# A macaron block's end by 128-query tiles in float32, with first-tile values placed among gate/up blocks, and an opening without GpSimd low parts

## The chip, the cores and the metric

One Trainium2 chip, 8 cores, one program on all of them with different data. The metric is the device time in microseconds of the slowest core. Engines: TensorE (PE; PEld are its weight loads), VectorE (DVE), ScalarE (ACT), GpSimd (POOL) and SyncE (SP), which issues DMA transfers. Each runs its own list of instructions in order and waits for the others through semaphores.

## The reference

Input x has shape (2, 1024, 256), float32. Heads H = 16 of DH = 128, hidden 256, inner 1024.

```python
def ffn(x):                                   # x: normalised tokens
    x = fwht(x * SU_ug) / 64                  # Walsh-Hadamard transform over 256
    up   = x @ W_up.T   * (Wscale_ug[:1024] * 64)
    gate = x @ W_gate.T * (Wscale_ug[1024:] * 64)
    h = fwht(silu(gate) * up * SU_dp) / 64    # over 1024
    return h @ W_down.T * (Wscale_dp * 64)

def attn(x):                                  # causal, ALiBi bias, 16 heads
    q, k, v = x @ Wq.T, x @ Wk.T, x @ Wv.T
    s = clip(q k^T / sqrt(128), -1024, 1024) + mask
    return softmax(s) v, projected by Wo

x = x + 0.5 * ffn(layernorm(x))
x = x + attn(layernorm(x))
x = x + 0.5 * ffn(layernorm(x))
```

## The kernel before, in words

A core owns 256 query tokens (two tiles of 128) of one of the two rows. It computes the first feed-forward part for all 1024 tokens of its row, attention for its own queries, and the second feed-forward part (from here FFN2) for its own queries. Attention goes by four quads of four heads; a unit `u` is one group of 32 own queries by four heads, eight units to a quad. Queries are multiplied into the key weights first, so keys and values are the normalised tokens themselves: `scores`, `bias`, `exp`, `norm`, `turn` (transposes of probabilities), `mix` (probabilities times tokens, by half of the queries and chunk of 128 hidden columns), item `z` (the values: mixes times Wv), `out` (times Wo, by pair of heads).

Nearly all products are written as three: an operand is split into a high part in float32r (copied by ACT) and a low part (the remainder, subtracted by DVE or POOL), and `mm3` (lines 66 to 70) multiplies high by high, high by low, and low by high. A product of plain float32 operands needs no split. A matmul on float32r of 512, 384 or 256 columns is one record of the profile; one of plain float32 operands is two; a transpose is one.

The order of work on all engines is one list, made by `schedule()` (lines 93 to 360). Each engine walks through it and takes the steps that concern it. Steps of the list:

- The opening: `warm_up` (PE multiplies zeros, lines 1175 to 1180, four products of 512 columns in float32), `ln1_stats` and `ln1_apply` (DVE statistics, POOL power, DVE scaling, lines 460 to 511), `ln1_turn` (PE transposes, ACT and DVE apply signs, lines 517 to 543), `had1` (Hadamard product, lines 577 to 601), `ug_split` for gate/up weight blocks 0 and 1 (ACT high part, POOL low part, line 947), `ug_hi` and `ug_lo` for the others (ACT and DVE), `up_gate` (lines 603 to 616), `dn_sum`, `dn_pair`, `dn_fold` (Hadamard transform of the down weights).
- The end, after the last unit (lines 323 to 360): `out` of pairs 4 and 5 (numbered from 0) among the mixes of the last quad, all four mixes, values of pairs 6 and 7 (lines 1133 to 1153), projections `out` 6 and 7, `residual`, `ln3_stats`, dummy products (`keep_warm`, lines 1182 to 1194: 9, 4 and 4 of 512 columns), `ln3_apply`, `ln3_turn`, `had2`, and then FFN2: eight blocks of `up_gate2` and `hid_split2` for both tiles at once, with `down2` four blocks behind (LEAD).

FFN2 goes in a pipeline: PE makes gate and up (double buffers in PSUM), ACT the silu of the gate (line 623), DVE the product with up (line 630), ACT its high part (line 638), DVE its low part (line 643), PE the down product.

SP's list: initial loads, later a ring of three buffers for attention's weights (line 895; a load waits until the low part of the weight three before it is done), a reload of the folded down weights, 2 MB (line 938), stores at the end.

Of the kernel before, what the change touches and what calls it, by code (L numbers as in the profile page):

```python
# [24 lines left out]
F32 = mybir.dt.float32  # L25
# [36 lines left out]
WARM_UP = 4  # L62
LAG = 3

# [25 lines left out]
QUAD2_WEIGHTS = {4: [("k", 3)], 5: [("q", 4)], 6: [("k", 4), ("q", 5)], 8: [("k", 5)]}  # L90


def schedule():
# [40 lines left out]
    for piece in (0, 1, 2):  # L134
        add("dn_sum", piece)
# [114 lines left out]
    for u in range(HG, UNITS):  # L250
# [17 lines left out]
        if quad > 0:  # L268
# [3 lines left out]
            if g == 6:  # L272
                if quad < QUADS - 1:
                    add("out", before)
                    add("weight", "o", before + 1)
                add("item", "z", quad - 1, before + 1, None)
                add("weight", "v", before + 2)
# [33 lines left out]
        if quad == QUADS - 1 and g in (1, 2):  # L311
            weights += [("vo"[g - 1], PAIRS - 1), ("o", PAIRS - 4 + g)]
# [68 lines left out]
LATE_SLOTS = {("v", PAIRS - 1): 0, ("o", PAIRS - 1): 2, ("o", PAIRS - 3): 1, ("o", PAIRS - 2): 3}  # L381
# [30 lines left out]
def item_bank_no(*item):  # L412
# [8 lines left out]
    return 0 if item[:3] == ("z", QUADS - 1, PAIRS - 1) else 7  # L421
# [237 lines left out]

def build(nc, x, ug, dn, ws_dp, wq, wk, wv, wo, c_small, c_bias, out):  # L660
    spill = nc.dram_tensor("w_dn_spill", [P, 2 * JC * D], F32).ap()
    whole = ExitStack()
    with whole:
# [8 lines left out]
        minus_half, scrap = sb("minus_half", [P, TT]), sb("scrap", [P, TT])  # L672
        w_ug = sb("w_ug", [P, 2, JC, 2, DC, P], F32R)
        keys = sb("keys", [P, 2, DC, S], F32R)
# [5 lines left out]
        own_x = sb("own_x", [P, QT, D])  # L680
        had = sb("had", [P, 2, P], F32R)
# [12 lines left out]
        with ExitStack() as fold:  # L694
# [4 lines left out]
            ws_rows = fb("ws_rows", [P, D])  # L699
        prob = sb("prob", [P, PROBS, S])  # L700
# [22 lines left out]
        with ExitStack() as attention:  # L723
# [3 lines left out]
            p_t = fb("p_t", [P, 2, (KT + 1) * 512], F32R)  # L727
            mixed = fb("mixed", [P, 2, DC, QT * 512], F32R)
            z_t = fb("z_t", [P, 2, 2, Q], F32R)
        with ExitStack() as second:  # L730
            fb = lambda n, shape, dt=F32: second.enter_context(nc.sbuf_tensor(n, shape, dt))
            y3, out_sb = fb("y3", [P, QT, D]), fb("out_sb", [P, QT, D])
            signed2 = fb("signed2", [P, 2, DC, Q], F32R)
            ffn2 = Ffn(nc, whole, second, "ffn2", Q, bank, w_ug, w_dn2, vec)
# [10 lines left out]
        dve_ug_lo = sem("dve_ug_lo")  # L745
# [13 lines left out]
        y_out = sem("y_out")  # L759

# [16 lines left out]

        def signed2_at(w):
            return lambda c: signed2[:, w, c, :]
# [91 lines left out]
        def last_out_bank(t):  # L871
            return bank[1 + 3 * t]
# [825 lines left out]
```

## Time and profile before

| | |
|---|---|
| median of 2 runs | 291.6 us (291.46 to 291.75) |
| the profiled execution, own time | 292.03 us |
| its span, slowest core (7) | 290.2 us |
| spans of cores 0 to 7 | 289.8, 289.8, 289.1, 289.7, 289.5, 288.9, 290.1, 290.2 us |
| granted clock, mean, all cores | 0.998 to 1.0 |
| busy in the span: PE, DVE, ACT, POOL | 278.9, 183.0, 143.7, 78.7 us |

How to read it: the span is the time from the first to the last instruction of a core; about 1.8 us of an execution's time lie outside it. Matmuls are pipelined, so the duration of one in a row includes about 0.17 us of run-through that overlaps with the next one; the distance from one start to the next is what a matmul costs. A row that merges several (x8) has that once at its end. PE busy does not say that the work is of use: dummy products count.

### The profile page before, as it was taken

The page shows a single profiled execution, that of the slowest core. Times are in us where ns is not written, and L with a number is a line of the kernel's source. Part 1 is how long each engine was busy: PE and PEld are TensorE (multiplying, and loading weights), DVE is VectorE, ACT ScalarE, POOL GpSimd, SP SyncE. Part 2 cuts the span into 40 slices and gives each one's busy share as a digit, 9 for nine tenths or more (in the row PEclk, how much of TensorE's full clock was granted, in tenths as well). Part 3 has the DMA queues.
Part 4 walks back from the last instruction along what each step waited for, and adds up shares of the span by engine and source line. Part 5 has one row for each costly group of instructions (what it writes and reads, how often), then busy time and mean ns, then how long its engine had stood idle before and what let it go on. Part 6 is the DMA issues. An engine that isn't in the chain of part 4 may idle for free.

```text
span 290.2 us, 4774 instructions; the slowest of 8 cores (288.9 to 290.2 us)
## 1 busy us (share of the span) xinstructions
PE 278.9 (96%) x1749; PEld 246.1 (85%) x1749; DVE 183.0 (63%) x443; ACT 143.7 (50%) x318; POOL 78.7 (27%) x91
## 2 busy tenths in 40 slices
PE   8799999999999899999999999999999999998995
PEld 3598789788889689899899998999968999887995
DVE  3689995774436868888446687366664686126442
ACT  2466435256334276877446566245654456141441
POOL 1400002116002145682256511036562241001000
PEclk9999999999999999999999999999999999999999
DMA  6960004951100003121024300003592000000001
GB/s 175 305 211 0 1 0 184 231 148 38 36 2 0 18 34 99 53 73 37 2 72 114 106 0 2 0 0 98 148 248 54 1 2 0 0 2 0 0 2 36
DMA packets 7894, 18.40 MB, mean 63 GB/s; under 512 B 960, under 2 KB 1728, under 8 KB 7488
## 3 DMA queue, kind: packets, MB, share of 16 engines
q1 hardware_dynamic: 7728, 17.96, 21.8%
q8 instruction: 14, 0.23, 0.3%
q10 hardware_dynamic: 144, 0.14, 0.2%
q14 instruction: 8, 0.07, 0.1%
HBM read 15.48 MB, written 2.36 MB: 61 GB/s over the span
## 4 chain that ended last, share of the span: by engine, by line
PE 88%; DVE 7%; ACT 2%; issue 1%; POOL 0%; POOLq 0%; DVEq 0%; ACTq 0%
PE bank L68 25%; PE bank L70 24%; PE bank L69 24%; PE bank L1053 5%; PE bank L1180 2%; PE bank L585 1%; PE bank L1128 1%; PE bank L522 1%; PE bank L1202 1%; PE bank L1069 1%; DVE y L509 1%; DVE prob L1512 1%; DVE p_t L1527 1%; DVE q_abs L1485 1%; DVE signed L542 0%
## 5 line engine op out<-in xcount | busy, mean ns | idle before, releaser
L986 POOL TENSOR_SCALAR prob<-prob,inv_sum 128x128 f32<-128x128 f32 (+7 forms) x32 | 23.9, 747 | 83.2 <-DVE inv_sum L1614 83.1
L980 POOL TENSOR_TENSOR w_split<-w_raw,w_split 128x512 fp32r<-128x512 f32 x28 | 36.0, 1292 | 26.1 <-ACT w_split L1309 26.1
L68 PE MATMUL bank<-ffn_y_t,w_ug 128*128 128x512 f32 (+1 forms) x104 | 36.5, 351 | 0.2
L70 PE MATMUL bank<-ffn_y_t,w_ug 128*128 128x512 f32 (+1 forms) x104 | 35.6, 342 | 0.0
L69 PE MATMUL bank<-ffn_y_t,w_ug 128*128 128x512 f32 (+1 forms) x104 | 35.6, 342 | 0.0
L68 PE MATMUL bank<-keys,q_abs 128*128 128x512 f32 (+2 forms) x88 | 31.6, 359 | 0.3 <-DVE q_abs L1485 0.3
L1534 DVE TENSOR_TENSOR mixed<-bank,mixed 128x512 fp32r<-128x512 f32 x16 | 11.1, 691 | 31.6 <-ACT mixed L1363 31.6
L70 PE MATMUL bank<-keys,q_abs 128*128 128x512 f32 (+2 forms) x88 | 30.7, 349 | 0.0
L69 PE MATMUL bank<-keys,q_abs 128*128 128x512 f32 (+2 forms) x88 | 30.6, 348 | 0.0
L68 PE MATMUL bank<-p_t,value 128*128 128x512 f32 (+2 forms) x80 | 29.9, 374 | 0.2 <-DVE p_t L1527 0.2
L1355 ACT ACTIVATE p_t<-bank 128x384 fp32r<-128x384 f32 (+3 forms) x48 | 21.2, 471 | 15.7 <-PE bank L1053 15.7
L70 PE MATMUL bank<-p_t,value 128*128 128x512 f32 (+2 forms) x80 | 28.9, 361 | 0.0
L69 PE MATMUL bank<-p_t,value 128*128 128x512 f32 (+2 forms) x80 | 28.8, 360 | 0.0
L1336 ACT ACTIVATE prob<-prob,minus_max 128x128 f32<-128x128 f32 (+7 forms) x32 | 24.7, 772 | 8.3 <-DVE minus_max L1512 8.2
L1527 DVE TENSOR_TENSOR p_t<-bank,p_t 128x384 fp32r<-128x384 f32 (+3 forms) x48 | 24.0, 529 | 6.2 <-ACT p_t L1355 6.2
L1495 DVE TENSOR_SCALAR bank<-bank 128x512 f32<-128x512 f32 (+3 forms) x48 | 25.7, 556 | 0.9 <-PE bank L70 0.9
L630 DVE SCALAR_TENSOR_TENSOR ffn_hid<-bank,small,ffn_silu 128x512 f32<-128x512 f32 (+1 forms) x24 | 15.8, 660 | 13.8 <-PE bank L70 12.6
L68 PEld LDWEIGHTS bank<-ffn_y_t,w_ug 128*128 128x128 f32 x104 | 19.6, 188 | 3.4 <-DVE ffn_y_t L599 0.7
L1053 PE MATMUL bank<-small,prob 128*128 128x128 f32 x144 | 20.9, 273 | 1.0 <-DVE p_t L1527 0.7
L638 ACT ACTIVATE ffn_hid_t<-ffn_hid 128x512 fp32r<-128x512 f32 (+1 forms) x20 | 10.9, 546 | 21.9 <-DVE ffn_hid L630 21.9
L70 PEld LDWEIGHTS bank<-ffn_y_t,w_ug 128*128 128x128 f32 x104 | 19.6, 188 | 2.5
L69 PEld LDWEIGHTS bank<-ffn_y_t,w_ug 128*128 128x128 f32 x104 | 19.6, 188 | 2.4 <-issue 0.2
(140 smaller groups left out, 703.9 us busy)
## 6 DMA issues: line engine op xcount, KB each, us to landing
raw_ug<-in_ug SPq DMA_DIRECT2D x8, 256.0 KB, 10.7
w_dn_spill<-q_abs SPq DMA_DIRECT2D x1, 2048.0 KB, 9.8
w_raw<-in_wv SPq DMA_DIRECT2D x8, 256.0 KB, 3.0
w_raw<-in_wo SPq DMA_DIRECT2D x8, 256.0 KB, 2.9
q_abs<-w_dn_spill SPq DMA_DIRECT2D x1, 2048.0 KB, 10.7
w_raw<-in_wq SPq DMA_DIRECT2D x6, 256.0 KB, 2.7
w_raw<-in_wk SPq DMA_DIRECT2D x6, 256.0 KB, 2.6
xs<-in_x SPq DMA_DIRECT2D x4, 256.0 KB, 7.5
```

The costliest lines, as they stand in the source:

```text
L68: nc.tensor.matmul(out, lhs[HI], rhs[HI], start=start, stop=False, **kw)
L69: nc.tensor.matmul(out, lhs[HI], rhs[LO], start=False, stop=False, **kw)
L70: return nc.tensor.matmul(out, lhs[LO], rhs[HI], start=False, stop=stop, **kw)
L630: nc.vector.scalar_tensor_tensor(self.hid[:, n % 2, :], self.up_ps[n % 2][:, 0:self.tokens], self.vec[:, j:j + 1], self.silu[:, n % 2, :], ...
L980: nc.gpsimd.tensor_tensor(split(*a, LO), w_raw[:, n % RAW, :], split(*a, HI).bitcast(F32), ALU.subtract).then_inc(w_lo, 1)
L986: nc.gpsimd.tensor_scalar(row, row, inv_sum[:, u % KT:u % KT + 1], 1.0, ALU.mult, ALU.mult)\
L1053: last = nc.tensor.transpose(turn_bank(k)[:, i * P:(i + 1) * P], prob[:, u % PROBS, t * P:(t + 1) * P], ident[:, :])
L1336: nc.scalar.activation(row, row, ACT.Exp, scale=-1.0, bias=minus_max[:, g:g + 1], accum_out=row_sum[:, g:g + 1]).then_inc(exp_done, 1)
L1355: nc.scalar.activation(turned_place(u, n, HI)[:, tiles, :], turned[:, tiles, :], ACT.Copy)\
L1495: nc.vector.tensor_scalar(ps, ps, CLIP, -CLIP, ALU.min, ALU.max).then_inc(clip_done, 1)
L1527: nc.vector.tensor_tensor(turned_place(u, n, LO)[:, tiles, :], turned[:, tiles, :], turned_place(u, n, HI)[:, tiles, :].bitcast(F32), ALU. ...
L1534: nc.vector.tensor_tensor(mixed[:, LO, c, cols], bank[4 + c], mixed[:, HI, c, cols].bitcast(F32), ALU.subtract).then_inc(mix_lo, 1)
```

## The change

1. The opening. `WARM_UP` 4 becomes 3. The low parts of gate/up blocks 0 and 1 move from POOL to DVE (`ug_split` is replaced by `ug_hi` on ACT and `ug_lo` on DVE). Block 0's low part stands behind the scaling of the second part, block 1's behind the signs of the second part. Two of the `dn_sum` steps move ahead of `had1` of part 1.
2. Mixes of the last quad are copied to SBUF once, in plain float32 (`raw_mixed`), without low parts. Mixes of the first half stand ahead of turn 29.
3. The values of the last two pairs are made for one tile of 128 queries at a time, in float32, with Wv loaded unsplit into `raw_qk` (`last_z`). The weight steps for v 6 and v 7 go, each with a copy by ACT and a low part by POOL.
4. The two last projections go by tile (`last_out`), then residual, LayerNorm, transposes, signs and Hadamard product by tile, these in plain float32 with one copy by ACT and one by DVE instead of high and low parts. Tile 0's stand among the second half's mixes and values, tile 1's among tile 0's gate/up blocks. All `keep_warm` goes.
5. FFN2 becomes 12 calls: blocks 0 to 3 of tile 0 alone, blocks 0 to 3 of tile 1 alone, both in plain float32 with weights reloaded unsplit (1 MB, SP, at the scores of unit 16), then blocks 4 to 7 for both tiles with `mm3` as before, whose inputs are split in one step (`y_split`). Products of silu and up are split as before, down products stay `mm3`.
6. Buffers of FFN2 lie over others whose data are no longer used.

```diff
-WARM_UP = 4
+WARM_UP = 3
+ALONE = 4
+CALLS = [(n, (t,)) for t in range(QT) for n in range(ALONE)] + [(n, (0, 1)) for n in range(ALONE, JC)]
...
-    add("ug_split", 0)
+    add("ug_hi", 0)
     add("ln1_apply", 1)
+    add("ug_lo", 0)
     add("had1", 0)
-    add("ug_split", 1)
     add("ln1_turn", 1)
     add("up_gate", 0, 0)
+    add("ug_hi", 1)
+    add("ug_lo", 1)
+    add("dn_sum", 0)
+    add("dn_sum", 1)
     add("had1", 1)
     add("up_gate", 1, 0)
...
     last = QUADS - 1
+    add("mix", last, 0, 0)
+    add("mix", last, 0, 1)
+    add("turn", UNITS - 3)
     add("out", 2 * last - 2)
-    add("mix", last, 0, 0)
-    add("turn", UNITS - 3)
+    add("turn", UNITS - 2)
     add("out", 2 * last - 1)
-    add("turn", UNITS - 2)
     add("turn", UNITS - 1)
-    add("mix", last, 0, 1)
     for c in range(DC):
-        add("mix", last, 1, c)
-    for pair in range(2):
-        add("item", "z", last, 2 * last + pair, None)
+        add("last_z", 0, c)
+    add("mix", last, 1, 0)
     add("silu_table")
-    add("out", 2 * last)
+    add("last_out", 2 * last, 0)
+    add("last_out", 2 * last + 1, 0)
     add("residual", 0)
-    add("out", 2 * last + 1)
-    for t in range(QT):
-        add("residual", 1 + t)
-        add("ln3_stats", t)
-    add("keep_warm", 5, 9)
-    for t in range(QT):
-        add("ln3_apply", t)
+    add("ln3_stats", 0)
+    add("ln3_apply", 0)
+    add("mix", last, 1, 1)
+    add("last_z", 1, 0)
     add("ln3_turn", 0)
-    add("keep_warm", 5, 4)
+    add("last_z", 1, 1)
     add("had2", 0)
-    add("keep_warm", 5, 4)
-    for n in range(LEAD):
-        add("up_gate2", n)
-        add("hid_split2", n)
-    for n in range(JC):
-        for half in range(2) if n == JC - 1 else [None]:
-            add("down2", n, half)
-        if n + LEAD < JC:
-            add("up_gate2", n + LEAD)
-            add("hid_split2", n + LEAD)
+    add("last_out", 2 * last, 1)
+    add("last_out", 2 * last + 1, 1)
+    add("residual", 1)
+    add("ln3_stats", 1)
+    add("call", 0)
+    add("call", 1)
+    add("call_split", 0)
+    add("call", 2)
+    add("ln3_apply", 1)
+    add("call_split", 1)
+    for m in range(3, ALONE):
+        add("call", m)
+        add("call_split", m - 1)
+    add("ln3_turn", 1)
+    for m in range(ALONE - 2):
+        add("call_down", m)
+    add("call_split", ALONE - 1)
+    add("had2", 1)
+    add("call_down", ALONE - 2)
+    add("call_down", ALONE - 1)
+    calls = len(CALLS)
+    for m in range(ALONE, calls):
+        add("call", m)
+        if m == ALONE:
+            add("y_split")
+        add("call_split", m)
+        if m - LEAD >= ALONE:
+            add("call_down", m - LEAD)
+    for m in range(calls - LEAD, calls - 1):
+        add("call_down", m)
+    for half in range(2):
+        add("call_down", calls - 1, half)
...
+            for c in range(DC):                                   # LastFfn.pe_call
+                if len(tiles) == 1:
+                    last = self.nc.tensor.matmul(out_ps[m % 2][:, cols], self.raw_ug[:, n, kind, c, :],
+                                                 self.raw_y[:, c, cols], start=c == 0, stop=c == DC - 1)
+                else:
+                    last = mm3(self.nc, out_ps[m % 2][:, cols], [self.w_ug[:, w, n, kind, c, :] for w in (HI, LO)],
+                               [self.y_t[:, w, c, cols] for w in (HI, LO)], c == 0, c == DC - 1)
...
+                elif kind == "scores" and a[0] == 2 * KT:          # SP
+                    sp.wait_ge(ffn1.up_done, G * JC)
+                    for j in range(ALONE):
+                        sp.dma_start(raw_ug2[:, j, :, :, :].rearrange("p k c n -> p (k c n)"), ug[j]).then_inc(ug2_in, 16)
                 elif kind == "scores" and a[0] == (QUADS - 1) * KT + 1:
+                    sp.wait_ge(item_done, item_no("q", QUADS - 1, PAIRS - 2, None) + 1)
+                    for k in range(2):
+                        sp.dma_start(raw_qk[:, k, :], wv[PAIRS - 2 + k]).then_inc(late_v_in, 16)
                     sp.wait_ge(s_done, last_score(QUADS - 2))
...
+                for k, pair in enumerate((PAIRS - 2, PAIRS - 1)):  # last_values(half, c)
+                    for i in range(2):
+                        at = c * 2 * DH + i * DH
+                        rhs = raw_mixed[:, HI, c, :].rearrange("p (g h r) -> p g h r", h=QUAD, r=OWN)\
+                            [:, half * HG:(half + 1) * HG, (2 * pair + i) % QUAD, :]
+                        last = nc.tensor.matmul(last_z_ps(half, pair)[:, i, :].rearrange("p (g r) -> p g r", r=OWN),
+                                                raw_qk[:, k, at:at + DH], rhs, start=c == 0 and i == 0,
+                                                stop=c == DC - 1, skip_group_check=True)
...
+                for b in range(DC):                                # had2(t)
+                    for c in range(DC):
+                        last = nc.tensor.matmul(had2_ps(b), minus_had[:, :] if b * c else raw_had, signed2[:, c, cols],
+                                                start=c == 0, stop=c == DC - 1)
...
-            def keep_warm(n, products):
```

## Rows read from the trace of the kernel before

**Rows 1.** Stretches on core 7: busy us (instructions) of PE, PEld, DVE, ACT, POOL

```profile
14.00:95.00 81.00, 80.75 (x486) 70.19 (x485) 55.81 (x117) 39.16 (x77) 10.61 (x16) 1.00 0.27 78
...
269.74:287.00 17.26, 17.26 (x144) 17.17 (x144) 7.47 (x17) 6.81 (x16) 0.00 (x0) 1.00 0.00 1
```

**Rows 2.** Timeline of PE, the end: start, duration, line, operands, count, idle before

```profile
237.25 0.36 PE L68 MATMUL bank<-w_split,z_t 128*128 128x256 f32 x1
...
251.14 0.48 PE L68 MATMUL bank<-p_t,value 128*128 128x512 f32 x1
...
255.73 0.36 PE L68 MATMUL bank<-mixed,w_split 128*128 128x256 f32 x1
...
259.80 0.39 PE L68 MATMUL bank<-w_split,z_t 128*128 128x256 f32 x1 [0.69 <-DVE z_t L1485]
...
262.77 2.23 PE L1194 MATMUL bank<-keys 128*128 128x512 f32 x9
...
269.74 0.39 PE L68 MATMUL bank<-ffn_y_t,w_ug 128*128 128x256 f32 x1
...
286.84 0.28 PE L70 MATMUL bank<-q_abs,ffn_hid_t 128*128 128x256 f32 x1
```

**Rows 3.** Timeline of PE, products of plain float32 operands with 128 columns

```profile
66.36 1.05 PE L1128 MATMUL bank<-near_bias,raw_qk 128*128 128x128 f32 x8
...
75.08 1.16 PE L1122 MATMUL bank<-raw_q,raw_qk 128*128 128x128 f32 x8 [0.25 <-DVE q_abs L1485]
```

**Rows 4.** Timeline of DVE, the second tile: its residual, and its scaling

```profile
263.55 0.42 DVE L1547 TENSOR_TENSOR own_x<-bank,own_x 128x256 f32<-128x256 f32 x1
...
265.61 0.41 DVE L509 TENSOR_SCALAR y<-own_x,ln_mean_var,ln_rstd 128x256 f32<-128x256 f32 x1 [0.46 <-POOL ln_rstd L479]
```

**Rows 5.** ACT: two silus in turn (timeline); copies of 256 and 128 columns (groups)

```profile
272.39 0.46 ACT L623 ACTIVATE ffn_silu<-bank,small 128x256 f32<-128x256 f32 x1
...
273.81 0.46 ACT L623 ACTIVATE ffn_silu<-bank,small 128x256 f32<-128x256 f32 x1
...
L638 ACT ACTIVATE ffn_hid_t<-ffn_hid 128x256 fp32r<-128x256 f32 x8 | 3.3, 418 | 6.1 <-DVE ffn_hid L630 6.1
...
L1355 ACT ACTIVATE p_t<-bank 128x128 fp32r<-128x128 f32 x8 | 2.2, 271 | 1.4 <-PE bank L1053 1.4
```

**Rows 6.** Timeline of the opening on core 7

```profile
6.17 0.74 DVE L509 TENSOR_SCALAR y<-xs,ln_mean_var,ln_rstd 128x256 f32<-128x256 f32 x2 [0.90 <-POOL ln_rstd L479]
...
9.91 1.81 DVE L509 TENSOR_SCALAR y<-xs,ln_mean_var,ln_rstd 128x256 f32<-128x256 f32 x2
9.96 1.29 POOL L947 TENSOR_TENSOR w_ug<-raw_ug,w_ug 128x512 fp32r<-128x512 f32 x1 [1.13 <-ACT w_ug L1280]
...
11.64 0.74 DVE L599 TENSOR_TENSOR ffn_y_t<-bank,ffn_y_t 128x256 fp32r<-128x256 f32 x2
...
12.53 0.36 PE L68 MATMUL bank<-ffn_y_t,w_ug 128*128 128x256 f32 x1
...
16.16 0.69 DVE L947 TENSOR_TENSOR w_ug<-raw_ug,w_ug 128x512 fp32r<-128x512 f32 x1
```

**Rows 7.** Warm-up and first transposes: cores 7, 7, 6, 4; then a fold, core 7

```profile
1.44 6.77 PE L1180 MATMUL bank<-own_x 128*128 128x512 f32 x8 [1.44 <-DVE own_x L1559]
8.04 0.60 PE L522 MATMUL bank<-small,y 128*128 128x128 f32 x4
...
8.02 0.63 PE L522 MATMUL bank<-small,y 128*128 128x128 f32 x4 [0.50 <-DVE y L509]
...
1.44 5.11 PE L1180 MATMUL bank<-own_x 128*128 128x512 f32 x8 [1.44 <-DVE own_x L1559]
...
33.42 0.86 PE bank L1202 x2
```

**Rows 8.** Loads: the reload on the page; weight splits on ACT and their waits

```profile
q_abs<-w_dn_spill SPq DMA_DIRECT2D x1, 2048.0 KB, 10.7
...
L1309 ACT ACTIVATE w_split<-w_raw 128x512 fp32r<-128x512 f32 x28 | 17.1, 625 | 6.3 <-PE bank L70 3.2 <-DMA w_raw<-in_wo 3.1
```

More of the change, by code:

```diff
@@ L276, in schedule @@
                 add("item", "z", quad - 1, before + 1, None)
-                add("weight", "v", before + 2)
+                if quad < QUADS - 1:
+                    add("weight", "v", before + 2)
             if g == 7 and quad < QUADS - 1:
@@ L680, in build @@
         own_x = sb("own_x", [P, QT, D])
+        with ExitStack() as late:
+            minus_had = late.enter_context(nc.sbuf_tensor("minus_had", [P, P], F32))
         had = sb("had", [P, 2, P], F32R)
@@ L727, in build @@
             p_t = fb("p_t", [P, 2, (KT + 1) * 512], F32R)
+            with ExitStack() as raw:
+                raw_mixed = raw.enter_context(nc.sbuf_tensor("raw_mixed", [P, 2, DC, QT * 512], F32))
             mixed = fb("mixed", [P, 2, DC, QT * 512], F32R)
             z_t = fb("z_t", [P, 2, 2, Q], F32R)
[L730 to L734, printed above, removed]
+        ffn2 = LastFfn(nc, whole, (raw_ug2, raw_y2, y_t2, silu2, hid2, hid_t2), bank, w_ug, w_dn2, vec)
         small_in, dn_in = sem("small_in"), sem("dn_in")
@@ L1170, in project, with last_values @@
[L1170 to L1173 removed]
+                                   i == 0 and pair == 0 and t == 0, False, skip_group_check=True)
+                last.then_inc(proj_done, 1)
+            def last_values(half, c):
+                if half == 0 and c == 0:
+                    pe.wait_ge(late_v_in, 32)
+                    pe.wait_ge(item_lo, len(SPLIT_ITEMS))
+                    pe.wait_ge(t_lo, len(TURNS) - 2)
+                elif c == 0:
+                    pe.wait_ge(mix_hi, MIXES.index((QUADS - 1, 1, 0)) + 1)
+                    pe.wait_ge(z_lo, 2)
+                pe.wait_ge(mix_hi, MIXES.index((QUADS - 1, half, c)) + 1)
+                for k, pair in enumerate((PAIRS - 2, PAIRS - 1)):
[6 more added lines that the diff above has]
+                                                stop=c == DC - 1, skip_group_check=True)
+                if c == DC - 1:
+                    last.then_inc(z_done, 1)
@@ new lines, in last_project @@
+            def last_project(pair, t):
+                pe.wait_ge(z_lo, 2 * t + pair % 2 + 1)
+                pe.wait_ge(w_lo, WEIGHTS.index(("o", pair)) + 1)
+                if t > 0:
+                    pe.wait_ge(r_done, t)
+                for i in range(2):
+                    last = mm3(nc, bank[6][:, t * D:(t + 1) * D],
+                               [z_place(pair)[:, w, i, t * P:(t + 1) * P] for w in (HI, LO)],
+                               [split("o", pair, w)[:, i * D:(i + 1) * D] for w in (HI, LO)],
+                               False, i == 1 and pair == PAIRS - 1, skip_group_check=True)
+                if pair == PAIRS - 1:
+                    last.then_inc(last_proj_done, 1)
@@ L1180, in warm_up @@
                     nc.tensor.matmul(bank[0], zeros[:, 0:P], zeros, start=True, stop=True)
-            def keep_warm(n, products):
-                if n == 6:
-                    for _ in range(products):
-                        nc.tensor.matmul(bank[n][:, 0:2 * P], had[:, 0, :], signed[:, HI, 0, 0:2 * P],
-                                         start=True, stop=True)
-                    return
-                if n == 4:
-                    pe.wait_ge(x1_done, 2 * G)
-                else:
-                    pe.wait_ge(mix_lo, len(MIXES))
-                for _ in range(products):
-                    nc.tensor.matmul(bank[n], keys[:, HI, 0, 0:P], keys[:, HI, 0, 0:GT], start=True, stop=True)
             def fold(k):
@@ L1362, in mixed_hi @@
                 act.wait_ge(mix_done, m + 1)
-                nc.scalar.activation(mixed[:, HI, c, half * 512:(half + 1) * 512], bank[4 + c], ACT.Copy)\
+                place = raw_mixed if quad == QUADS - 1 else mixed
+                nc.scalar.activation(place[:, HI, c, half * 512:(half + 1) * 512], bank[4 + c], ACT.Copy)\
                     .then_inc(mix_hi, 1)
@@ L1616, in _ @@
                     turned_lo(*a)
-                elif kind == "mix":
+                elif kind == "mix" and a[0] < QUADS - 1:
                     mixed_lo(*a)
```

240 lines of the change are left out of this document (171 added, 69 removed).

## The prediction

> **What bounds the kernel now.** The view by stretches comes first. From 14 to 95 us TensorE (PE) is busy 80.75 of 81 us, and in the last feed-forward block 17.26 of 17.26 us [rows 1]: the kernel is bound by PE's instruction stream nearly everywhere, so other engines matter only where PE stands still or is kept going with work that nobody reads. The timeline of PE in the end shows such a place [rows 2]. The last projection ends at 262.77 us, and the first gate/up product starts at 269.74 us. In these 6.97 us PE runs 17 dummy products (9, 4 and 4 in the schedule; the first nine take 2.23 us), four transposes and eight Hadamard products, and waits. The chain behind it is a LayerNorm: residual, statistics, power, scaling, transposes, signs, Hadamard, splits. A second hole is the 0.69 us wait ahead of 259.80. In the opening, the timeline shows PE held by four warm-up products (core 7) or by the first tokens (core 6), and then by a chain through VectorE (DVE) to 12.53 us [rows 6, 7].
>
> **The end: same work, other order.** From 237.25 us (projection of pair 4) to 255.73 us (start of the last values) PE runs mixes, turns and two projections. The change only reorders these, 18.48 us, and drops DVE's four low parts of the last quad's mixes. I carry them over at 18.48 us. From 255.73 to the last product (286.84, plus one pitch: 286.96) the kernel before takes 31.23 us. The kernel after needs there, on PE:
> - Values of the last quad in float32: 4 steps of 4 products. A float32 product with 128 columns is two records. Eight records take 1.05 us, so (1.05 - 0.17)/8 = 0.11 us each [rows 3]; the other row gives (1.16 - 0.17)/8 = 0.124 with a start included. 32 records.
> - Hadamard products in float32: 2 tiles of 4 products, 16 records.
> - Gate/up alone: 8 calls of 4 products, 64 records.
> - So 112 float32 records, at 0.11 us 12.3 us (13.9 at 0.124).
> - Projections of the last two pairs: 24 records, from 259.80 to 262.77, 2.97 us. Four transposes of 128 columns, one record each: 0.44 us.
> - Gate/up of blocks 4 to 7 for both tiles, 48 records, and downs, 48 records, at 17.26/144 = 0.12 us [rows 1]: 5.75 us each.
>
> The sum is 12.3 + 2.97 + 0.44 + 11.5 = 27.2 us, against 31.23: 4.0 us less, if PE does not wait. The products themselves get dearer by 12.3 - (24 + 8 + 48) x 0.12 = 2.7 us; the dummies and the waits that go are worth 6.7 us.
>
> **Does PE wait?** Three places.
> (1) Tile 0's chain. Residual to scaled tile took 2.47 us for one tile (263.55 to 266.02 [rows 4]). It now runs under the last mix (second half, second chunk), 251.14 to 255.73 = 4.59 us [rows 2], plus one values step (0.88). Covered with some 3 us to spare. If this cover were gone it would cost 2.5 us.
> (2) Tile 1's chain. Count from the end of its projection. Four calls take 4 x 0.88 = 3.52 us of PE. On DVE, the scaling stands behind residual, statistics and the products of calls 0 to 2. The third of these can end only about 3 x 0.88 + 0.5 = 3.15 us in; scaling (0.41) makes it 3.6. So its transposes wait 0.1 us. Then two downs (0.72 us) cover the signs, which stand behind call 3's product and one low part: another 0.1 to 0.2 us of waiting. The remaining downs (0.72) cover the copies of the Hadamard result. Some 0.3 us in all.
> (3) Calls 4 to 7 follow each other without downs. ScalarE (ACT) and DVE go round in a loop: silu, product, high part, next silu. At 256 columns a round takes 273.81 - 272.39 = 1.42 us [rows 5]. For 128 columns I take 0.14 us off each of three operations (418 ns at 256 against 271 ns at 128 columns [rows 5]): 1.0 us a round, against 0.88 of PE. Four rounds lose 0.5 us, and the y_split of 512 columns put among them some 0.3; but two PSUM buffers let the loop fall behind by nearly a round before PE waits, and from call 8 on PE takes 1.44 + 0.36 = 1.8 us a call. I take 0, with 0.5 as the bound above.
> The new mixes ahead of turn 29 start earlier than their high parts can be copied, behind the last exponential; nothing on PE waits for these before the values step. After reordering, a gap of 0.1 us here or there stays. With 0.3 us of waits the end gains 3.7 us; from 1.6 (0.124 us a record, 1.1 us of waits) to 4.6 (the unchanged part closing gaps too).
>
> **The opening.** The GpSimd (POOL) low part of block 0 takes 1.29 us from 9.96 us, and DVE's scaling of two tiles beside it takes 1.81 us, where the same two took 0.74 at 6.17 [rows 6]. The low part moves to DVE at 0.69 us, as at 16.16 [rows 6]. So DVE is free at 9.91 + 0.74 + 0.69 = 11.34 instead of 11.64: the Hadamard low parts and with them the first gate/up block come 0.3 to 0.4 us earlier. The transposes of part 1, which had to wait for the scaling's end at 11.72, no longer hold it, since their tiles are ready at 10.65. Block 1's low part and two sums of the down weights go into DVE's free time after 13 us. From 14 us PE is dense, so 0.35 us carries through. Bounds: 0 (if another engine is late next, as ACT's high part of block 1, moved behind the signs) to 0.45.
> Three warm-up products instead of four: core 7's eight records last until 8.04, so 1.1 us goes there. Core 6 however waits 0.50 us for its tokens and starts at 8.02 anyway [rows 7], and it is only 0.1 us shorter than core 7 in span. The slowest core counts: 0.1 at most, I take 0.
>
> **Loads.** On SP's queue four more blocks (1 MB) stand at scores 16 and 0.5 MB of raw value weights ahead of the 2 MB reload; two weights fewer go through the ring. The reload took 10.7 us, and only once did a weight split wait for its load (3.1 us [rows 8]), when the ring filled at first. What queues behind are ring loads; SP's waits there are for things long done. Nothing is wanted from the reload before the first down, some 50 us later. Cost 0; if a ring load came late, PE would stand for at most one landing, about 3 us.
>
> **Sum.** -3.7 - 0.35 = -4.05 us. The profiled execution took 292.03 us, and its span was 290.2, so 1.8 us lie around it. That execution is 0.4 us above the median of the runs, 291.6. So I forecast 287.5 us.
>
> **The rivals.**
> *The clock rises late on some core.* A warm-up record takes 6.77/8 = 0.85 us on core 7, all the way to the end, and 0.86 us for two of the same form in the folds later, 0.43 each: the opening runs at 1.2 GHz, half rate, though the row of the granted clock prints 1.00. Core 4's eight take 5.11 us: its clock rose midway, while core 7's rose only with its last record [rows 7]. With six records (5.1 us, to 6.6 us) cores like 7 stop before that point and then stand idle for tokens. Then the transposes (4 x 0.11), Hadamard (8 x 0.12) and second transposes run at half: +1.85 us; and part of the first block, +0.5. Price 1.9 to 3, say 2 on the slowest core, giving 289.5. Against it: the waits between these steps were no trouble once the clock was up.
> The Trainium skill, "TensorE: Matmul & The Clock Gate", Part 1, says that the array is throttled by default and that activity releases it; by that rule, shortening the warm-up and dropping the dummies are both risks. The trace agrees with the first half (0.85 against 0.43 us). In the end PE stays dense, so dropping the dummies should cost nothing.
> *Slower than before: the clock stays down.* The same place, but the gaps of the opening keep it at half rate until PE is dense. From 12 us each further us costs half a us. Counting 1.85 for the steps before, it outweighs the whole gain of 4.05 once the clock is still low at 12.2 + 2 x 2.2 = 16.6 us; at 18 us the time is 287.5 + 1.85 + 2.9 = 292.3. Against: up_gate and Hadamard follow each other without a gap from 12.5 us.
> *ACT and DVE bound the narrow calls.* If fixed costs keep the round at 1.42 us, four rounds cost 4 x (1.42 - 0.88) = 2.2 us, less one round's buffer of 0.9, and the first four calls some 0.5: +1.8, 289.3. For: silu and products hardly idle there already. Against: 271 ns at 128 columns.
> *More than forecast.* Records at 0.105 us, no waits, gaps ahead of 255.73 closed too, and a slowest core that was held by its warm-up: -5.5 to -6, 285.9.
>
> **How the numbers follow.** Chances: forecast 0.58, clock late 0.20, clock down 0.05, narrow calls 0.08, more than forecast 0.09. The likeliest case alone spans 286.6 to 288.6. For 8 in 10 the range goes from 285.8 to 290.0: it takes in the late clock and the narrow calls, and leaves out the clock that stays down and the end of the best case. Faster by over 2% means below 285.8, slower above 297.4; 2% is about what a measurement of this kernel can tell from no change. From the best case and the edge of the forecast: faster 0.11. Slower 0.02. Within 2%: 0.87.
>
> **What would show it.** From the last quad's first mix on, PE without a hole above 0.3 us, 112 float32 records at 0.11 us, and some 46.0 us from there to the last product (49.7 from 237.25 before). No DVE scaling above 0.8 us in the opening; the first gate/up block 4.1 us after the first transposes start (4.5 before). In every core the transposes at 0.11 us, else the clock. Wrong would be: a hole ahead of the second tile's Hadamard or call 8, float32 records above 0.12, weights late at their split, or the spans of some cores longer by 2 us from the opening.

## The result: 289.6 us against 292.3 us, and the profile after

The changed kernel takes 289.59 us (median of 11 runs, 288.47 to 290.32). The kernel before, run beside it, takes 292.26 us (10 runs). The ratio is 0.9904, interval 0.9886 to 0.9923: 2.7 us less where 4.05 were forecast. The forecast of 287.5 us was 2.1 us too low. 0.7 of this is its starting point: it was taken from the median of two runs, 291.6, and ten runs give 292.26. The other 1.4 us is gain that did not come, and that is what the experiments are about. Times and ratios are of executions in the chip's fast state; one execution each of e7 and e8 was in the slow one and is left out.

| | before | after |
|---|---|---|
| the profiled execution, own time | 292.03 us | 289.59 us |
| its span, slowest core | 290.2 us (core 7) | 287.4 us (core 2) |
| time outside the span | 1.8 us | 2.2 us |
| spans of the cores | 288.9 to 290.2 us | 285.0 to 287.4 us |
| granted clock, mean of a core | 0.998 to 1.0 | 0.988 to 1.0 |
| busy, slowest core: PE, DVE, ACT, POOL | 278.9, 183.0, 143.7, 78.7 us | 277.1, 181.4, 144.8, 73.6 us |

The first view is that of the cores: span and mean granted clock of each core of the kernel after.

```profile
core 0: 285.4 us, clock 0.999
core 1: 285.0 us, clock 1.000
core 2: 287.4 us, clock 0.988
core 3: 286.2 us, clock 0.994
core 4: 286.5 us, clock 0.993
core 5: 286.6 us, clock 0.994
core 6: 285.9 us, clock 1.000
core 7: 286.6 us, clock 0.993
```

Spans go with the clock. The three cores at 0.999 or 1.000 have spans of 285.0 to 285.9 us, the four at 0.993 or 0.994 at 286.2 to 286.6, the one at 0.988 at 287.4. Before, no core was under 0.998. The page's row of the granted clock in 40 slices (tenths, slowest core) says where it was lost:

```profile
PEclk9599999999999999999999999999999999999999
```

Only the second slice, 7 to 14 us, is low: the opening. The stretches below show it on core 2, which falls, and on core 1, which does not; the third figure from the end of a row is the granted clock (1.00 is 2.4 GHz, 0.50 is 1.2 GHz).

```profile
core 2: us, PE busy (x) PEld busy (x) DVE busy (x) ACT busy (x) POOL busy (x), PEclk, DMA share, GB/s
7.00:9.00 2.00, 0.96 (x4) 0.59 (x4) 1.73 (x7) 0.56 (x2) 0.12 (x1) 0.74 1.06 338
9.00:11.00 2.00, 1.33 (x6) 1.36 (x7) 1.96 (x5) 0.80 (x2) 0.58 (x1) 0.50 1.06 328
11.00:13.00 2.00, 1.83 (x9) 1.46 (x8) 1.32 (x4) 1.59 (x5) 0.00 (x0) 0.50 0.92 228
13.00:15.00 2.00, 2.00 (x11) 2.00 (x11) 1.96 (x5) 0.60 (x2) 0.00 (x0) 0.55 1.00 326
...
core 1: us, PE busy (x) PEld busy (x) DVE busy (x) ACT busy (x) POOL busy (x), PEclk, DMA share, GB/s
7.00:9.00 2.00, 0.82 (x5) 0.64 (x6) 1.83 (x8) 1.36 (x3) 0.70 (x1) 1.00 1.08 334
9.00:11.00 2.00, 1.44 (x12) 1.20 (x11) 2.00 (x7) 1.20 (x4) 0.00 (x0) 1.00 1.03 319
11.00:13.00 2.00, 1.88 (x16) 1.91 (x17) 1.87 (x4) 0.71 (x2) 0.00 (x0) 1.00 0.90 260
```

From 9 us to shortly before 15 us core 2 is at half rate, though PE is busy for nearly all the time from 11 us on; core 1 is at full rate throughout. The timeline of PE shows the price, first on core 2 and then on core 1: six warm-up records, first transposes, Hadamard, second transposes, first gate/up products (start, duration, operands, count, idle before). A row of DVE stands among those of core 2.

```profile
1.44 4.36 PE L1347 MATMUL bank<-own_x 128*128 128x512 f32 x6 [1.44 <-DVE own_x L1730]
7.80 0.96 PE L549 MATMUL bank<-small,y 128*128 128x128 f32 x4 [2.00 <-DVE y L536]
9.67 2.05 PE L612 MATMUL bank<-signed,had 128*128 128x256 f32 x8 [0.90 <-DVE signed L569]
9.83 0.73 DVE L536 TENSOR_SCALAR y<-xs,ln_mean_var,ln_rstd 128x256 f32<-128x256 f32 x2
11.51 1.05 PE L549 MATMUL bank<-small,y 128*128 128x128 f32 x4
12.73 0.55 PE L69 MATMUL bank<-ffn_y_t,w_ug 128*128 128x256 f32 x1 [0.17 <-DVE ffn_y_t L626]
...
1.44 4.60 PE L1347 MATMUL bank<-own_x 128*128 128x512 f32 x6 [1.44 <-DVE own_x L1730]
7.08 0.63 PE L549 MATMUL bank<-small,y 128*128 128x128 f32 x4 [1.03 <-DVE y L536]
8.81 1.19 PE L612 MATMUL bank<-signed,had 128*128 128x256 f32 x8 [1.10 <-DVE signed L569]
9.84 0.60 PE L549 MATMUL bank<-small,y 128*128 128x128 f32 x4
11.12 0.36 PE L69 MATMUL bank<-ffn_y_t,w_ug 128*128 128x256 f32 x1 [0.69 <-DVE ffn_y_t L626]
```

The Hadamard products take 2.05 us on core 2 and 1.19 on core 1, the second transposes 1.05 and 0.60. It is not that the clock had never risen: six warm-up records took 4.36 us, 0.73 each, where the half rate gives 0.86 and the full rate 0.43 [rows 7]. So it rose in the warm-up and fell again in the idle time behind it. On cores 3, 4, 5 and 7 the first transposes still take 0.63 us, at full rate, and the fall comes between 9 and 11 us.

A ruler for this is the distance from the first transposes to the first gate/up product of 512 columns. It is 11.2 us on every core before, 10.76 on the three cores after whose clock does not fall, 11.67 to 11.77 on cores 3, 4, 5 and 7 (0.9 to 1.0 lost), and 12.57 on core 2 (1.8 lost).

The end on core 2, timeline of PE and of its weight loads (PEld): the five transposes of a turn ahead of the last quad's first mix, that mix, values, the first tile's Hadamard, the weight load of the second tile's projection, calls 0 to 3, second transposes, second Hadamard, calls of tile 1, first call for both tiles, last product. It answers to [rows 2].

```profile
237.81 0.71 PE L1183 MATMUL bank<-small,prob 128*128 128x128 f32 x5
238.27 0.48 PE L69 MATMUL bank<-p_t,value 128*128 128x512 f32 x1
...
247.30 1.95 PE L1312 MATMUL bank<-raw_mixed,raw_qk 128*128 128x128 f32 x16
...
261.74 0.83 PE L1338 MATMUL bank<-signed,small 128*128 128x128 f32 x6
...
262.84 0.19 PEld L69 LDWEIGHTS bank<-w_split,z_t 128*128 128x128 f32 x1 [0.23 <-DVE z_t L1778]
...
264.37 3.73 PE L720 MATMUL bank<-raw_y,raw_ug 128*128 128x128 f32 x32
268.03 0.44 PE L1390 MATMUL bank<-small,y 128*128 128x128 f32 x2
...
269.22 0.91 PE L1338 MATMUL bank<-signed,small 128*128 128x128 f32 x6
...
270.90 3.74 PE L720 MATMUL bank<-raw_y,raw_ug 128*128 128x128 f32 x32
274.39 0.36 PE L69 MATMUL bank<-y_t,w_ug 128*128 128x256 f32 x1
...
284.43 0.28 PE L71 MATMUL bank<-q_abs,hid_t 128*128 128x256 f32 x1
```

From the turn to the last product it is 46.6 us here and 46.5 on the other cores, 50.06 on every core before: 3.5 us less. The dummies are gone, and no hole of PE is above some 0.2 us, run-through left out. The two largest, 0.2 us each, stand ahead of the second tile's projection at 262.84, which waits for DVE's low part of the values, and ahead of the second tile's Hadamard. Two of 0.1 us stand behind the first four calls and ahead of a turn at 244.20.

### The profile page after: what moved, and what is told of

Same layout as the page of the kernel before. It is cut to its first block, busy times and chain, and to the rows that moved or that the text cites. A ratio compares the mean times of both kernels' runs of the same rounds, so it can differ in the third digit from the quotient of the medians.

```text
span 287.4 us, 4844 instructions; the slowest of 8 cores (285.0 to 287.4 us)
## 1 busy us (share of the span) xinstructions
PE 277.1 (96%) x1762; PEld 247.6 (86%) x1762; DVE 181.4 (63%) x451; ACT 144.8 (50%) x328; POOL 73.6 (26%) x87
## 4 chain that ended last, share of the span: by engine, by line
PE 89%; DVE 5%; ACT 1%; DMA 1%; issue 1%; POOL 0%; DVEq 0%; ACTq 0%; POOLq 0%
PE bank L69 25%; PE bank L71 24%; PE bank L70 24%; PE bank L1183 5%; PE bank L720 2%; PE bank L612 2%; DMA xs<-in_x 1%; PE bank L1258 1%; PE bank L1312 1%; PE bank L1355 1%; PE bank L1199 1%; PE bank L549 1%; DVE prob L1687 1%; DVE p_t L1702 1%; PE bank L1338 1%
## 5 line engine op out<-in xcount | busy, mean ns | idle before, releaser
L1108 POOL TENSOR_TENSOR w_split<-w_raw,w_split 128x512 fp32r<-128x512 f32 x26 | 33.4, 1293 | 22.4 <-ACT w_split L1469 22.4
L69 PE MATMUL bank<-ffn_y_t,w_ug 128*128 128x512 f32 (+1 forms) x72 | 27.9, 387 | 0.2 <-DVE ffn_y_t L626 0.2
L70 PE MATMUL bank<-ffn_y_t,w_ug 128*128 128x512 f32 (+1 forms) x72 | 27.0, 375 | 0.0
L71 PE MATMUL bank<-ffn_y_t,w_ug 128*128 128x512 f32 (+1 forms) x72 | 27.0, 375 | 0.0
L1709 DVE TENSOR_TENSOR mixed<-bank,mixed 128x512 fp32r<-128x512 f32 x12 | 8.3, 691 | 24.8 <-ACT mixed L1524 24.8
L1183 PEld LDWEIGHTS bank<-small,prob 128*128 128x128 f32 x144 | 16.8, 141 | 3.0 <-issue 1.6
L69 PEld LDWEIGHTS bank<-keys,q_abs 128*128 128x128 f32 x88 | 16.6, 189 | 1.9 <-DVE q_abs L1660 0.5
L657 DVE SCALAR_TENSOR_TENSOR ffn_hid<-bank,small,ffn_silu 128x512 f32<-128x512 f32 x16 | 12.0, 748 | 9.7 <-PE bank L71 7.8
L71 PEld LDWEIGHTS bank<-keys,q_abs 128*128 128x128 f32 x88 | 16.6, 188 | 1.8
L70 PEld LDWEIGHTS bank<-keys,q_abs 128*128 128x128 f32 x88 | 16.6, 189 | 1.5
## 6 DMA issues: line engine op xcount, KB each, us to landing
q_abs<-w_dn_spill SPq DMA_DIRECT2D x1, 2048.0 KB, 10.9
```

The lines of the kernel that those rows point to most:

```text
L69: nc.tensor.matmul(out, lhs[HI], rhs[HI], start=start, stop=False, **kw)
L70: nc.tensor.matmul(out, lhs[HI], rhs[LO], start=False, stop=False, **kw)
L71: return nc.tensor.matmul(out, lhs[LO], rhs[HI], start=False, stop=stop, **kw)
L657: nc.vector.scalar_tensor_tensor(self.hid[:, n % 2, :], self.up_ps[n % 2][:, 0:self.tokens], self.vec[:, j:j + 1], self.silu[:, n % 2, :], ...
L1108: nc.gpsimd.tensor_tensor(split(*a, LO), w_raw[:, n % RAW, :], split(*a, HI).bitcast(F32), ALU.subtract).then_inc(w_lo, 1)
L1183: last = nc.tensor.transpose(turn_bank(k)[:, i * P:(i + 1) * P], prob[:, u % PROBS, t * P:(t + 1) * P], ident[:, :])
```

## The experiments

The main theory (A in the expectations): the end gives what was forecast, and the missing microsecond is lost in the opening, where three warm-up products leave the clock to fall again on some cores. The rivals put the loss into the new end (B) or into the new order of the opening (C). The eight kernels ran on another chip of the same kind, on which the kernel before takes 294.2 us (e1 to e4) and 294.4 us (e5 to e8); each ratio is against it.

**e1: the changed kernel with four warm-up products.**

```diff
-WARM_UP = 3
+WARM_UP = 4
```

> The changed kernel with four warm-up products instead of three, nothing else. Theory A (the clock: with three products TensorE stops at about 6.5 us, stands idle for tokens and falls to half rate on some cores until about 13 us): the granted clock is 1.0 on all cores or nearly all in the opening, no core's span above 286.5 us (287.4 to 287.8 in most executions with three), and the time falls by 1.0 to 1.5 us against the changed kernel, to about 0.986 of the kernel before. Theory B (what is missing to the forecast lies in the end, and the half rate is hidden by waits for other engines): same time as the changed kernel, 0.990. Theory C (the opening's clock falls for its own gaps between transposes, Hadamard and first block, not for the short warm-up): clock rows of 0.5 stay on as many cores, 0.990.

Measured: 289.91 us, ratio 0.986 (0.9846 to 0.9875), 4.1 us less than before. That excludes the 0.990 of theories B and C. The opening on core 2, by stretches:

```profile
9.00:11.00 2.00, 1.47 (x12) 1.42 (x12) 2.00 (x6) 1.15 (x4) 0.58 (x1) 1.00 0.98 324
11.00:13.00 2.00, 1.32 (x12) 1.20 (x11) 2.00 (x6) 1.42 (x4) 0.00 (x0) 1.00 0.97 299
```

The clock is at 1.00 on all eight cores from 7 to 15 us, and the ruler reads 10.73 to 10.79 us on seven of them (11.40 on core 6, whose tokens came earliest). One product of zeros brings back what had been missing. The spans, 286.9 to 287.9 us, are above the 286.5 that was expected, as this chip is slower (last section). That 4.1 us is just the predicted sum is in part chance: some 0.4 us of it is clock that the kernel before loses on this chip (e4), and some 0.3 us is lost outside the span.

**e2: the kernel before with three warm-up products.**

```diff
-WARM_UP = 4
+WARM_UP = 3
```

> The kernel before with three warm-up products instead of four, nothing else. Theory A: some cores fall to half rate between about 7 and 13 us as in the changed kernel, and the slowest core gets 1 to 2 us longer: ratio 1.003 to 1.007. Theory B: no change, or 0.1 us less (0.999), since core 6 waits for its tokens anyway. Theory C: no change in time; the old opening keeps its clock.

Measured: 294.84 us, ratio 1.0026 (1.0014 to 1.0038), just under the 1.003 to 1.007 of theory A. PE on core 6, timeline:

```profile
1.44 4.28 PE L1180 MATMUL bank<-own_x 128*128 128x512 f32 x6 [1.44 <-DVE own_x L1559]
7.91 1.09 PE L522 MATMUL bank<-small,y 128*128 128x128 f32 x4 [2.19 <-DVE y L509]
9.90 2.04 PE L585 MATMUL bank<-signed,had 128*128 128x256 f32 x8 [0.90 <-DVE signed L542]
```

The same picture without any of the rest of the change: 2.19 us idle, then everything at half rate. Five of eight cores fall, and the ruler reads 12.46 to 13.42 us on them, against 11.23 on the other three. In time it is only 0.8 us, and the likely reason is that on this chip the kernel before loses the clock on some core in many of its own executions too. Those were not traced, but their mean granted clocks are on record. On this chip every traced core with a mean of 0.984 or less had fallen in the opening (e8 aside, whose clock falls in the end). Such a core is in 12 of 19 executions of the kernel before, and in all 12 of e2.

**e3: the new end alone**, with the old order of the opening, low parts on POOL and four warm-up products.

```diff
-WARM_UP = 3
+WARM_UP = 4
-    add("ug_hi", 0)
+    add("ug_split", 0)
     add("ln1_apply", 1)
-    add("ug_lo", 0)
     add("had1", 0)
+    add("ug_split", 1)
...
-    add("ug_hi", 1)
-    add("ug_lo", 1)
-    add("dn_sum", 0)
-    add("dn_sum", 1)
...
```

> The new end alone: the changed kernel with the opening of the kernel before (GpSimd low parts of blocks 0 and 1, old order, four warm-up products). The prediction gives the end 3.7 us and the opening 0.35 us: ratio 0.987, span of the slowest core about 286.7 us, the distance from the last quad's first mix to the last product 46.3 us as in the changed kernel. Theory A gives the same 0.987 to 0.988, thus faster than the changed kernel by 0.8 us, although a part of the change is undone. Theory B: 0.990 to 0.991, slower than the changed kernel by 0.3 us.

Measured: 291.44 us, ratio 0.991 (0.9896 to 0.9924): a miss, some 1 us above what was expected. It is the number of theory B, but not for B's reason: the end takes 46.51 us from the turn to the last product, as in the changed kernel. What it lacks is lost in the opening again, on core 2 (stretches):

```profile
11.00:13.00 2.00, 1.17 (x7) 0.86 (x7) 1.67 (x4) 1.48 (x4) 1.26 (x2) 0.80 0.93 265
13.00:15.00 2.00, 2.00 (x11) 2.00 (x11) 0.91 (x2) 0.59 (x2) 0.55 (x1) 0.50 1.05 366
```

On this core the tokens came late: warm-up to 7.08 us, transposes at 8.30, Hadamard, and then another 0.83 us of idle time ahead of the second transposes, which wait for DVE's scaling beside POOL's low part. The core's span is 289.3 us, the other seven are at 286.8 to 287.9; and 0.4 us more than before lie outside the span. A core with a mean clock of 0.984 or less is in all five executions of e3 and in none of the four of e1, and the two differ in the order of the opening alone. So four warm-up products do not hold the clock by themselves; the order behind them counts too. Which of its holes does it is not shown: the new order has no 0.83 us ahead of the second transposes, but 0.69 us behind them, and core 6 of e8 holds its clock in the old order after 1.35 us of idle time behind the warm-up.

**e4: the new order of the opening alone**, with four warm-up products and the old end.

```diff
-    add("ug_split", 0)
+    add("ug_hi", 0)
     add("ln1_apply", 1)
+    add("ug_lo", 0)
     add("had1", 0)
-    add("ug_split", 1)
...
+    add("ug_hi", 1)
+    add("ug_lo", 1)
+    add("dn_sum", 0)
+    add("dn_sum", 1)
...
```

> The new order of the opening alone, with four warm-up products, in the kernel before: low parts of blocks 0 and 1 on VectorE, two sums of the down weights earlier. The prediction: 0.35 us less (0 to 0.45), ratio 0.9985 to 1.0; VectorE's scaling of two tiles takes 0.74 us instead of 1.81 beside GpSimd's low part. Theory A: the same, with the clock at 1.0. Theory C: the new order's own gaps let the clock fall on some cores, and it is 1 us slower, 1.003.

Measured: 293.17 us, ratio 0.9969 (0.9957 to 0.9981), 0.9 us less; the forecast for this part was 0.35. From the first transposes to the first gate/up product it takes 4.02 to 4.05 us against 4.5, so the order itself gives 0.45. The rest goes with the clock: no core of the profiled execution falls in the opening, not even core 3, whose transposes start at 8.58 after 1.3 us of idle time. The slowest core's span is 290.9 to 291.9 us over eight executions, against 291.6 to 292.8 for the kernel before, and a core with a mean clock of 0.984 or less is in 1 of the 8, against 12 of 19.

**e5: the changed kernel again**, with no edit, on the chip of the other runs.

> The changed kernel itself once more, as the ground for the other runs of this group on the same chip. Theory A (three warm-up products leave TensorE idle before the tokens come, and the clock falls on some cores): in each execution one or more cores with granted clock 0.5 somewhere between 7 and 14 us, ratio 0.989 to 0.992.

Measured: 291.56 us, ratio 0.9902 (0.9878 to 0.9925), the first result again. Three of eight cores fall; core 3 is at 0.50 from 9 to 15 us and has the longest span, 288.9 us. Against e1 it is 1.2 us by the ratios (0.0042 x 294) and 1.5 us by the medians (291.56 - 289.91, less 0.17 between the two values of the kernel before). That is the price of leaving out the fourth product.

**e6: three warm-up products, and small dummies where PE waits**: two of 256 columns behind the first transposes, one behind the second.

```diff
     add("ln1_turn", 0)
+    add("fill", 2)
...
     add("ln1_turn", 1)
+    add("fill", 1)
...
```

> The changed kernel, three warm-up products, and dummy products of zeros in two later gaps of the opening: two float32 products of 256 columns after the first transposes, one after the second (0.43 us each at full clock, gaps of 1.1 and 0.7 us). Theory A1 (the idle time from the end of the warm-up at 6.5 us to the tokens is what counts): the clock falls as often as in the changed kernel, ratio 0.990, or 0.992 since dummies at half rate take 1.7 us in a gap of 1.1. Theory A2 (it is all idle time of the opening together): the fills hold the clock on most cores, ratio 0.986 to 0.988. Rival (dummies delay the Hadamard product even at full clock): first gate/up block later by 0.3 us or more on cores whose clock stays up.

Measured: 290.98 us, ratio 0.9885 (0.9863 to 0.9906): between e5 and e1, and not told apart from either by the intervals. One core falls, core 7, which has the longest idle time behind its warm-up (5.87 to 8.10 us); its clock is down (0.77) before the first dummy can start. Dummies behind the transposes come too late for such a core. On six of the others the first gate/up block stands 4.04 or 4.05 us behind the first transposes, as without dummies, so they are not in the way.

**e7: the same dummies with four warm-up products.**

```diff
-WARM_UP = 3
+WARM_UP = 4
...
+    add("fill", 2)
...
+    add("fill", 1)
...
```

> The changed kernel with four warm-up products and the same three dummy products in the gaps. Theory A: nothing left to gain over four products alone, 0.986, with 11.0 us or less from the first transposes to the first 512-column product on every core (10.75 without dummies). If dummies keep a core with late tokens from falling, the slowest executions go and it is 0.985. If the dummies are in the way: 0.987 to 0.988.

Measured: ratio 0.9853 (0.9834 to 0.9871), the profiled execution 289.75 us. No core falls, the ruler reads 10.72 to 10.82 us on seven cores, and the result cannot be told from e1. The dummies cost nothing and bring nothing once the fourth product stands.

**e8: the kernel before without its 17 dummy products in the end.**

```diff
-    add("keep_warm", 5, 9)
...
-    add("keep_warm", 5, 4)
...
-    add("keep_warm", 5, 4)
```

> The kernel before without its 17 dummy products in the end, nothing else. The prediction took 6.7 us for the dummies and waits as a hole that only a new order fills. If dummies cost by themselves (they stand in the way of the transposes and of the Hadamard product): up to 1 us faster, 0.997. If they hold the clock and nothing else: without them TensorE is idle for most of 7 us after the last projection, the granted clock falls to 0.5 in the last block, and 17.3 us of products take 2 to 6 us longer: 1.007 to 1.02. If the clock doesn't fall in that time: 1.000.

Measured: ratio 1.0086 (1.0067 to 1.0106), 2.5 us slower; the profiled execution takes 296.63 us. Stretches of the end on core 6:

```profile
262.00:266.00 4.00, 2.72 (x23) 2.51 (x21) 2.69 (x8) 1.04 (x2) 0.51 (x1) 1.00 0.00 0
266.00:270.00 4.00, 1.68 (x6) 1.07 (x7) 2.16 (x7) 0.84 (x2) 0.71 (x2) 0.68 0.00 0
270.00:274.00 4.00, 3.07 (x15) 2.77 (x14) 0.85 (x2) 0.77 (x2) 0.00 (x0) 0.50 0.00 0
```

PE has little to do in the LayerNorm (1.68 us busy of 4 from 266 us), its clock falls on all eight cores, and the Hadamard and the first gate/up products run at half rate. From the turn to the last product it is 52.4 to 53.3 us, 2.4 to 3.2 more than with dummies. The dummies had held the clock. The new end wins not by dropping them but by having useful products in their place.

The cores of one profiled execution of each kernel, by the granted clock in stretches of 2 us from 7 to 15 us:

| kernel | warm-up products | opening | cores that fall | gain against before |
|---|---|---|---|---|
| before, first chip | 4 | old | 0 | |
| after, first chip | 3 | new | 5 | 1.0% |
| e5 (after) | 3 | new | 3 | 1.0% |
| e2 | 3 | old | 5 | -0.3% |
| e6 | 3 | new, dummies | 1 | 1.2% |
| e3 | 4 | old | 1 | 0.9% |
| e4 | 4 | new | 0 | 0.3% |
| e7 | 4 | new, dummies | 0 | 1.5% |
| e1 | 4 | new | 0 | 1.4% |

The version to keep is e1: one constant beside the changed kernel, and 1.2 to 1.5 us faster than it.

## Why the prediction was right and where it was wrong

The measured 289.6 us lies inside the stated range, 285.8 to 290.0, and outside the 286.6 to 288.6 us of the likeliest case. The range holds it because it had been widened for the late clock and the narrow calls.

**The end, -3.7 forecast, -3.5 measured: right in its main steps, with one wait missed.** The first four calls are 32 records in 3.73 us with one run-through of 0.17: 0.111 us each, against the 0.11 taken from [rows 3]. Cover of tile 0's chain: residual to scaled tile took 2.4 us under the last mix, done at 257.7 us, and its transposes start at 260.61. Tile 1's scaling was to end 3.6 us behind its projection, which ends at 264.37; DVE has it at 267.57 + 0.41 = 267.98, 3.6 us behind, and the transposes wait 0.1 us as forecast. The Hadamard waits 0.2 us (0.1 to 0.2 forecast). The narrow calls: ACT's silus of tile 1 (timeline).

```profile
272.65 0.35 ACT L732 ACTIVATE silu<-bank,small 128x128 f32<-128x128 f32 x1
...
273.87 0.35 ACT L732 ACTIVATE silu<-bank,small 128x128 f32<-128x128 f32 x1
...
274.85 0.35 ACT L732 ACTIVATE silu<-bank,small 128x128 f32<-128x128 f32 x1
```

A round is 0.98 us once y_split is out of the way (1.22 with half of it), 1.0 forecast, slower than PE's 0.88; and PE goes from the last narrow call into the wide ones at 274.39 with no hole, as the two buffers were said to allow. So the rival of ACT and DVE as the bound is out. The wait that was missed is that of the second tile's projection for DVE's low part of the values, 0.2 us at 262.84; with the 0.1 us ahead of the turn at 244.20 PE waits some 0.6 us and not 0.3, which is more than the 0.2 us that the end lacks.

**The opening's order, -0.35 forecast, -0.45 measured: right, at the upper bound that was given.** The scaling takes 0.73 us, 1.81 before [rows 6], as its row said it would once POOL's low part was gone. The first gate/up block stands 4.04 us behind the first transposes, 4.1 forecast. The Trainium skill, "SBUF — State Buffer", section "SBUF: two separate sides", says that VectorE, in a two-port mode or with two inputs in SBUF, and GpSimd share a pair of ports, which the one that starts first holds for its whole instruction while the other stands still. The traces fit it: 1.8 us before and in e3, where the low part is on POOL, against 0.73 us after and in e4. What the forecast did not see is that the order also bears on the clock: with four warm-up products e3 loses it on some core in every execution and e1 does not, and e4 gains 0.9 us and not 0.45.

**Three warm-up products instead of four, 0 forecast, +1.2 to 1.5 us measured: wrong.** This is the step that failed: "so 1.1 us goes there", "0.1 at most, I take 0". It counted the warm-up as time that PE spends, and on core 7 of before as time that it blocks. Its worth is the clock that it leaves behind. The rival "the clock rises late on some core" had the right place and, at 289.5 us, nearly the right time, with a chance of 0.20; but its mechanism was another, and that its time came so near is luck. It put 2 us on the clock, where 1.2 to 1.5 was measured, and it knew neither of the 0.7 us in the starting point nor of the time outside the span. It took the idle time behind the warm-up as harmless once the clock was up: "the waits between these steps were no trouble once the clock was up". In the profiled execution of the kernel before, with eight records ahead of them, they were none. With six, the clock had risen on all cores by the time of the first transposes (four in 0.63 us on seven cores; 0.96 on core 2, where it was already falling), and on five cores it fell with them or behind them. The sign that the prediction named for being wrong showed itself: the span of core 2 is 2.4 us above that of core 1, and 1.8 us of it is the opening, by the ruler.

The Trainium skill, "TensorE: Matmul & The Clock Gate", Part 1, says that the array is at half rate by default, that activity releases it, and that it goes back when idle. The traces agree: the warm-up's records (0.85 us, then faster) and e8's 0.50 behind an idle LayerNorm. In the opening the measurement decides, and it goes further: the clock fell although PE was busy for part of the time (0.63 of 2 us from 7 to 9 us on core 3 of e5). The forecast used the first two for the opening; the third it weighed for the end alone.

Why some cores fall and others do not is not settled. Idle time behind the warm-up does not sort them by itself: in the profiled execution after, core 3 falls after 0.67 us of it, and core 0 holds after 1.56. In e2 three cores with no idle time there at all fall later, at 9 to 13 us; their warm-up, 5.5 us for six records, had run at half rate nearly to its end. With eight records and the new order, a core held after 1.5 us idle (e1 core 4). The runs show that the records ahead and the order of the steps behind both count.

**Time outside the span, unchanged by the forecast, +0.2 to 0.45 us measured: not foreseen.** It is 1.75 to 1.85 us in every execution of the kernel before and of e2, e4 and e8, and 1.77 to 2.35 (medians 2.0 to 2.25) in those with the new end. So it goes with the end, not with the opening or the clock. Its cause was not tested and stays open.

**The sum.** End -3.5, order -0.45, outside +0.3, clock +1.2 to 1.5: -2.15 to -2.45, against -2.67 measured. The clock's term was measured on the other chip. The remainder of 0.2 to 0.5 us is within the interval, which is 1.1 us wide (0.0037 x 292), 0.54 to each side.

**Loads, 0 forecast: right.** Of the weight splits on ACT and the reload, groups of the page after:

```profile
L1469 ACT ACTIVATE w_split<-w_raw 128x512 fp32r<-128x512 f32 x26 | 15.8, 624 | 3.2 <-PE bank L71 3.2
...
q_abs<-w_dn_spill SPq DMA_DIRECT2D x1, 2048.0 KB, 10.9
```

No split on ACT waits for its load any more (3.1 us before [rows 8]), and the reload takes 10.9 us against 10.7.

**"Dropping the dummies should cost nothing": right, for the reason given.** PE stays dense and the granted clock is 1.00 from 236 to 284.5 us. e8 puts the price of an idle LayerNorm at 2.5 us.

## What to carry to other kernels

A warm-up is to be judged by the clock in the steps behind it, on every core, not by the time it takes: here two more records of zeros, in time in which PE waits for tokens on most cores, keep 1.2 to 1.5 us. Look at the granted clock of all cores in short stretches, since a mean of 0.988 hides a fall that sets the slowest core. In this kernel the dummy products could go where real work took their place at once (e1), and not where only a wait stayed behind (e8).

## What the runs showed of the hardware that was not expected

The clock can fall a few microseconds after it has risen, with PE partly busy: core 3 of e5 runs its first transposes at full rate at 7.77 us, four in 0.63 us, and is at 0.50 from 9 to 15 us, by stretches:

```profile
7.00:9.00 2.00, 0.63 (x4) 0.42 (x4) 1.83 (x8) 0.72 (x2) 0.15 (x1) 0.94 1.02 353
9.00:11.00 2.00, 1.50 (x7) 1.53 (x8) 2.00 (x5) 0.64 (x2) 0.55 (x1) 0.50 1.04 310
```

A fall costs a core 0.8 to 2.2 us, by the ruler, in this opening.

The chip of the experiments shows a mean granted clock of about 0.81, neither of the two levels, for some time after the start of dense work, in every kernel traced there, on all cores but two, with PE busy without a gap; core 7 of e1, by stretches:

```profile
16.00:20.00 4.00, 4.00 (x31) 3.80 (x30) 3.21 (x6) 2.92 (x6) 0.00 (x0) 1.00 0.64 213
20.00:24.00 4.00, 4.00 (x17) 3.31 (x16) 3.90 (x7) 2.15 (x5) 0.00 (x0) 0.82 0.02 4
24.00:28.00 4.00, 4.00 (x17) 3.34 (x16) 3.80 (x7) 2.78 (x5) 0.00 (x0) 0.81 0.00 0
```

It is back at 1.00 from 40 us, and on the first chip it is 1.00 all along. From the first product of 512 columns to the turn ahead of the end it is 217.4 to 217.5 us on every core of the first chip, before and after, and 219.2 to 219.3 on six cores of e2. Cores 4 and 5 of e2, which stay at 1.00 from 20 to 44 us, take 217.5 there too. So the stretch at 0.81 costs 1.7 us, most of the 2 us by which the kernel before is slower on this chip (294.2 against 292.3). All kernels run there have it, so the ratios are little touched: 0.9904 and 0.9902 for the same kernel on the two chips.
